# First batch's rows and turned slot embeddings made inside the attention; raw logits kept bank by bank

### What is the reference?

```python
# B, T, C = 2, 2048, 256; 8 experts of 128 slots; f32
h = layernorm(x) * (1 + ca) + sa
x = x + ga * attention(h)              # one head, key j kept if j >= i - 16
h = layernorm(x) * (1 + cb) + sb
# soft mixture
xn = rms_norm(h, gamma_x)
se = rms_norm(slot_embeds, gamma_slot)                 # [8, 128, 256]
logits = einsum('bsd,etd->bset', xn, se)
dispatch = softmax(logits, axis=1)                     # over the 2048 rows
slots = einsum('bsd,bset->betd', xn, dispatch)
processed = gelu(slots @ w1) @ w2
combine = softmax(logits.reshape(b, s, e * t), axis=-1)  # over the 1024 slots
x = x + gb * einsum('bnd,bsn->bsd', processed, combine)
# second layer: a state-space block with 8 heads, and an expert-choice mixture
```

### Which lines change?

In the attention, the normalised rows of batch 0 are written into the key and value slot that batch 1 does not use, two row tiles at a time in steps 24 to 31: VectorE modulates, ScalarE squares, VectorE clamps, GpSimd raises to the power, VectorE scales. The slot embeddings are scaled earlier (steps 17 to 24), and turned and split in four jobs in steps 27 to 30. The mixture starts with four turns into different PSUM banks. Raw logits are copied out of each bank by ScalarE as soon as it is full; maxima are taken from the copy bank by bank, and exponentials from the copy; the next expert's logits wait for one bank at a time. Many of the mixture's buffers get places over those of the attention. Cut to its core:

```diff
         kbb, sgn = by_two(keys0[:, 1, GW:GW + C]), keys0[:, 1, GW + C:2 * GW]
+        m.area_at, m.seh_at = kh_at, hs_at
+        m.seh = nc.alloc_sbuf_tensor_at("o_seh", [P, CH, NS], FR, offset=hs_at)
+        m.sel = nc.alloc_sbuf_tensor_at("o_sel", [P, CH, NS], FR, offset=q_at)
+        tiles_of = lambda v, k: [v[:, k, i * C:(i + 1) * C] for i in range(2)]
+        m.xn = [v[:, i, :] for v in (vals0, vals1) for i in range(GT)] + [t for v in (keys0, keys1) for k in range(CH) for t in tiles_of(v, k)]
+        gx, ssx = m.mod[:, 1, GA, :], m.tmp[:, 0:NTB]
         part, top, lifted, nmax = sb("b_part", [P, 2, NG]), sb("b_top", [P, 2]), sb("b_lifted", [P, 2]), sb("b_nmax", [P, 2])
...
         GATED_AT = 2
-        SQUARES_AT = 17
+        SQUARES_AT, HALF_AT, TURN_AT = 9, 19, 27
+        pairs_at = {24: [0], 25: [1], 26: [2], 27: [3], 28: [4, 5], 29: [6, 7]}
+
+        def pairs_of(n):
+            return pairs_at.get(n, [])
         def jobs_of(n):
...
                     out += [("q", p, o) for o in range(CH)] + [("v", p, o) for o in range(GT // 2)]
-            return out
+            return out + [("e", j // 2, j % 2) for j in range(2 * CH) if n == TURN_AT + j]
         def probs_of(n):
...
                 nc.gpsimd.tensor_tensor(m.x[:, group, :], m.x[:, group, :], over(m.vrow[:, GROUPS[p][0]], GT), ALU.add).then_inc(s["rowed"], 1)
-            half_gpsimd()
-            pool.wait_ge(s["clamped"], 1)
-            nc.gpsimd.tensor_tensor(ss[:], ss[:], m.neghalf[:, 0:E], ALU.pow).then_inc(s["se_powed"], 1)
+            for q in range(NTB // 2):
+                pool.wait_ge(s["row_clamped"], q + 1)
+                nc.gpsimd.tensor_tensor(ssx[:, 2 * q:2 * q + 2], ssx[:, 2 * q:2 * q + 2], m.neghalf[:, 0:2], ALU.pow).then_inc(s["row_powed"], 1)
         @block.tensor
...
                     last = nc.tensor.transpose(dst[:, k * P:(k + 1) * P], hs[:, p % 2, k, o * P:(o + 1) * P], m.ident[:])
+                last.then_inc(s["t_ready"], 1)
+
+            def turn_embeddings(job):
+                _, k, half = job
+                dst = free(job)
+                pe.wait_ge(s["embedded"], E)
+                for i in range(GT):
+                    last = nc.tensor.transpose(dst[:, i * P:(i + 1) * P], m.se[:, half * GT + i, k * P:(k + 1) * P], m.ident[:])
                 last.then_inc(s["t_ready"], 1)
...
                         act.wait_ge(s["s_ready"], blocks_to[last_user[p - 2] + 1])
-                    nc.scalar.activation(qh[:, p % 2, o, :], src, ACT.Identity, bias=m.qb[:, o:o + 1]).then_inc(s["hi_done"], 1)
+                    nc.scalar.activation(qh[p % 2][:, o, :], src, ACT.Identity, bias=m.qb[:, o:o + 1]).then_inc(s["hi_done"], 1)
                 elif kind == "v":
                     if GROUPS[p][0] and slot(p) < NG:
                         act.wait_ge(s["pv_done"], probs_to[NTB])
                     t = slot(p) * GT + o * 2
                     nc.scalar.copy(vh[:, t:t + 2, :].rearrange("p t c -> p (t c)"), src).then_inc(s["hi_done"], 1)
+                elif kind == "e":
+                    if p == 0 and o == 0:
+                        act.wait_ge(s["weighed"], NGR)
+                        act.wait_ge(s["t_ready"], at["k", NGR - 1, CH - 1] + 1)
+                    nc.scalar.copy(m.seh[:, p, o * GW:(o + 1) * GW], src).then_inc(s["hi_done"], 1)
                 else:
...
                     nc.scalar.activation(junk[:], m.se[:, e], ACT.Square, accum_out=ss[:, e:e + 1]).then_inc(s["squared"], 1)
+                for q in pairs_of(n - 1):
+                    for t in (2 * q, 2 * q + 1):
+                        act.wait_ge(s["row_normed"], t + 1)
+                        if t:
+                            act.wait_ge(s["row_squared"], t)
+                        nc.scalar.activation(junk[:], m.xn[t], ACT.Square, accum_out=ssx[:, t:t + 1]).then_inc(s["row_squared"], 1)
                 for job in probs[EARLY:]:
...
                 elif kind == "q":
-                    nc.vector.scalar_tensor_tensor(out=ql[:, p % 2, o, :], in0=src, scalar=m.qb[:, o:o + 1], in1=qh[:, p % 2, o, :].bitcast(F32),
+                    nc.vector.scalar_tensor_tensor(out=ql[p % 2][:, o, :], in0=src, scalar=m.qb[:, o:o + 1], in1=qh[p % 2][:, o, :].bitcast(F32),
                                                    op0=ALU.add, op1=ALU.subtract).then_inc(s["lo_done"], 1)
                 elif kind == "v":
                     t = slot(p) * GT + o * 2
                     two = lambda v: v[:, t:t + 2, :].rearrange("p t c -> p (t c)")
                     nc.vector.tensor_tensor(two(vl), src, two(vh).bitcast(F32), ALU.subtract).then_inc(s["lo_done"], 1)
+                elif kind == "e":
+                    if p == 0 and o == 0:
+                        dve.wait_ge(s["s_ready"], blocks_to[last_user[NGR - 2] + 1])
+                    cols = slice(o * GW, (o + 1) * GW)
+                    nc.vector.tensor_tensor(m.sel[:, p, cols], src, m.seh[:, p, cols].bitcast(F32), ALU.subtract).then_inc(s["lo_done"], 1)
                 else:
...
                 dve.wait_ge(s["se_powed"], 1)
-                nc.vector.scalar_tensor_tensor(out=m.se[:, e], in0=m.se[:, e], scalar=ss[:, e:e + 1], in1=gamma[:], op0=ALU.mult, op1=ALU.mult)
+                nc.vector.scalar_tensor_tensor(out=m.se[:, e], in0=m.se[:, e], scalar=ss[:, e:e + 1], in1=gamma[:],
+                                               op0=ALU.mult, op1=ALU.mult).then_inc(s["embedded"], 1)
+
+            def modulate(q):
+
+                dve.wait_ge(half_powed, 1)
+                for t in (2 * q, 2 * q + 1):
+                    nc.vector.scalar_tensor_tensor(out=m.xn[t], in0=m.x[:, t, :], scalar=m.mean[:, t:t + 1], in1=m.mod[:, 0, CB, :],
+                                                   op0=ALU.subtract, op1=ALU.mult).then_inc(s["row_centred"], 1)
+                for t in (2 * q, 2 * q + 1):
+                    dve.wait_ge(s["row_centred"], t + 1)
+                    nc.vector.scalar_tensor_tensor(out=m.xn[t], in0=m.xn[t], scalar=m.rstd[:, t:t + 1], in1=m.mod[:, 0, SB, :],
+                                                   op0=ALU.mult, op1=ALU.add).then_inc(s["row_normed"], 1)
+
+            def clamp(q):
+                dve.wait_ge(s["row_squared"], 2 * q + 2)
+                nc.vector.tensor_scalar(ssx[:, 2 * q:2 * q + 2], ssx[:, 2 * q:2 * q + 2], 1e-24, None, ALU.max).then_inc(s["row_clamped"], 1)
+
+            def rows_normed(q):
+                dve.wait_ge(s["row_powed"], q + 1)
+                dve.wait_ge(s["gx_done"], 1)
+                for t in (2 * q, 2 * q + 1):
+                    nc.vector.scalar_tensor_tensor(out=m.xn[t], in0=m.xn[t], scalar=ssx[:, t:t + 1], in1=gx,
+                                                   op0=ALU.mult, op1=ALU.mult).then_inc(s["row_done"], 1)
             stats(0)
...
                     low(job)
+                for q in pairs_of(n - 2):
+                    rows_normed(q)
                 if n >= 0:
                     update(n)
+                for q in pairs_of(n - 1):
+                    clamp(q)
+                for q in pairs_of(n):
+                    modulate(q)
                 for p in range(1, NGR):
...
                     weights_low(1)
-                if n == SQUARES_AT + E - 2:
+                if n == HALF_AT:
                     half_vector()
+                    dve.wait_ge(s["gx_in"], 16)
+                    nc.vector.tensor_scalar(gx, gx, float(C) ** 0.5, None, ALU.mult).then_inc(s["gx_done"], 1)
                 if n == SQUARES_AT + E - 1:
                     slot_scales()
-                if SQUARES_AT + E <= n < NT - 1:
+                if SQUARES_AT + E <= n < SQUARES_AT + 2 * E:
                     slot_embeddings(n - SQUARES_AT - E)
-                    if n == NT - 2:
-                        for e in range(n - SQUARES_AT - E + 1, E):
-                            slot_embeddings(e)
 HID = 4 * C
...
         NH = NTB // 2
-        def staged(g):
-
-            return pT[:] if g % 2 == 0 else pL[:, HALF:T].rearrange("p (k n) -> p k n", k=CH)
+        upper_half = pL[:, HALF:T].rearrange("p (k n) -> p k n", k=CH)
+
+        def staged(b, g):
+
+            return (pT[:], upper_half)[g % 2] if b else (pT[:], pO[:], upper_half, pT[:])[g]
+
+        def bank(b, et, g):
+
+            return (b * E + et) * NG + g + 1
         turn_at = {q: q + 1 for q in range(PAIRS - 1)}
...
                     dve.wait_ge(s["y_ready"], b * E)
-                nc.vector.tensor_tensor(xTl[:, :, cols], staged(g), xTh[:, :, cols].bitcast(F32), ALU.subtract).then_inc(s["xT_low"], 1)
+                nc.vector.tensor_tensor(xTl[:, :, cols], staged(b, g), xTh[:, :, cols].bitcast(F32), ALU.subtract).then_inc(s["xT_low"], 1)
             def maxima(b, et):
                 n = b * E + et + 1
-                dve.wait_ge(s["l_ready"], n)
-                nc.vector.reduce_max(nmax[:, et % 2:et % 2 + 1], pL[:], axis=AX).then_inc(s["max_done"], 1)
+                for g in range(NG):
```

(139 more changed lines are left out.)

42 lines of the change are left out of this document (18 added, 24 removed).

### Where does the old version spend its time?

One profiled execution on the slowest core, in us unless ns is written; L12 is line 12 of the kernel. 1 busy time (PEld: TensorE's weight loads), 2 busy tenths in 40 slices (PEclk: granted clock), 3 DMA queues, 4 the chain that ended last, 5 costly groups with the idle time before them and its releaser, 6 DMA issues. The chain is left out here.

```text
span 1868.7 us, 24809 instructions
## 1 busy us (share of the span) xinstructions
PE 1685.0 (90%) x9107; PEld 1372.1 (73%) x9107; DVE 1194.6 (64%) x2503; ACT 705.5 (38%) x1360; POOL 569.5 (30%) x430
## 2 busy tenths in 40 slices
PE   6889989957999989979982999999979999999996
PEld 4678878945886778766872788888846666888886
DVE  5776576563444454754475789999977733666663
ACT  2223333332331423332423666666620212454451
POOL 3211111000000101432152566666610021677774
PEclk9999999987999999999995999999989999999999
DMA  6000000010010000010105212222220012565653
GB/s 208 1 1 1 1 1 1 1 48 1 1 46 0 1 12 6 18 62 6 56 29 191 94 58 64 69 61 73 63 86 23 23 47 72 156 162 131 164 126 34
DMA packets 72913, 102.90 MB, mean 55 GB/s; under 512 B 14669, under 2 KB 53721, under 8 KB 72537
## 3 DMA queue, kind: packets, MB, share of 16 engines
q1 hardware_dynamic: 58840, 82.81, 13.6%
q0 software_dynamic: 12288, 17.31, 5.2%
q10 hardware_dynamic: 1664, 1.18, 0.2%
HBM read 77.19 MB, written 23.47 MB: 54 GB/s over the span
## 5 line engine op out<-in xcount | busy, mean ns | idle before, releaser
L1607 POOL DMA_INDIRECT k_xe<-rows_dram,idx x64 | 83.3, 1302 | 203.6 <-DVE idx L2396 134.6
L2461 POOL DMA_INDIRECT out<-k_eo,idx x64 | 117.2, 1832 | 75.4 <-DVE k_eo L2553 60.7
L1288 PE MATMUL d_pO<-d_xn,mod 128*128 128x256 f32 x512 | 121.5, 386 | 2.9 <-ACT mod L1168 2.9
L1333 PE MATMUL d_pO<-d_sp,d_raw 128*128 128x257 f32 x512 | 116.1, 385 | 2.6 <-ACT d_raw L1182 2.6
L1333 PEld LDWEIGHTS d_pO<-d_sp,d_raw 128*128 128x128 f32 x512 | 97.0, 192 | 17.5 <-ACT d_raw L1182 3.5
L1288 PEld LDWEIGHTS d_pO<-d_xn,mod 128*128 128x128 f32 x512 | 94.6, 192 | 17.1 <-ACT mod L1168 6.0
L61 PE MATMUL b_pO<-b_vh,b_ph 128*128 128x256 f32 x302 | 89.3, 296 | 13.0 <-DVE b_pl L601 13.0
L496 ACT ACTIVATE b_p<-b_pS,b_nmax 128x2048 f32<-128x2048 f32 (+14 forms) x32 | 40.6, 1269 | 153.2 <-DVE b_nmax L617 153.2
L62 PE MATMUL b_pO<-b_vh,b_pl 128*128 128x256 f32 x302 | 86.7, 287 | 0.0
L63 PE MATMUL b_pO<-b_vl,b_ph 128*128 128x256 f32 x302 | 86.6, 287 | 0.0
L1750 ACT ACTIVATE g_dlm<-g_cumb,g_cs 128x128 f32<-128x128 f32 x256 | 78.4, 392 | 4.9 <-DMA g_cumb<-cum_dram 4.9
(11 more groups left out here) (448 smaller groups left out, 5186.0 us busy)
## 6 DMA issues: line engine op xcount, KB each, us to landing
g_cumb<-cum_dram SPq DMA_DIRECT2D x32, 512.0 KB, 4.0
k_wf<-in_WgT SPq DMA_DIRECT2D x16, 512.0 KB
k_wf<-in_WuT SPq DMA_DIRECT2D x16, 512.0 KB
k_wf<-in_WdT SPq DMA_DIRECT2D x16, 512.0 KB
rows_dram<-h_hx SPq DMA_DIRECT2D x32, 136.0 KB, 3.6
x<-in_x SPq DMA_DIRECT2D x8, 512.0 KB, 9.6
d_w<-in_w SPq DMA_DIRECT2D x4, 1024.0 KB, 6.2
uT_dram<-d_ug SPq DMA_DIRECT2D x16, 256.0 KB, 2.4
```

What stands on the lines that cost most here:

```text
L1288: last = nc.tensor.matmul(pO[:, et % 2, 0:C], eT[g % 2][:, j * P:(j + 1) * P], xn[:, g * GT + j, :], start=g == 0 and j == 0, stop=g == NG ...
L1333: last = nc.tensor.matmul(pO[:, t % 2, 0:PW], raw[:, e, t * P:(t + 1) * P], proc[:, e, :], start=e == 0, stop=e == E - 1)
L1607: nc.gpsimd.indirect_dma_start(out=m.xe[:, e % 2, t, :], out_offset=None, in_=m.rows, in_offset=bass.IndirectOffsetOnAxis(ap=column(m, e, ...
L2461: nc.gpsimd.indirect_dma_start(out=out, out_offset=bass.IndirectOffsetOnAxis(ap=column(m, e, t), axis=0), in_=eo[:, e % 2, t, :], in_offse ...
```

### How fast was the old version?

| | |
|---|---|
| median of 3 runs | 1871.52 us (1871.41 to 1872.63) |
| profiled execution, its own time | 1870.5 us |
| span of the profile | 1868.7 us |
| TensorE (PE) busy | 1685.0 us, 90% |
| VectorE (DVE) busy | 1194.6 us, 64% |
| ScalarE (ACT) busy | 705.5 us, 38% |
| GpSimd (POOL) busy | 569.5 us, 30% |
| mean granted TensorE clock | 0.955 |

### What was predicted before the run?

The prediction took TensorE to be bound by the hand-over from attention to mixture, not arithmetic. Its terms, 35 + 6.4 - 1.9 - 3 = 36.5 us plus a little for the clock, gave 1834 us, range 1825 to 1846.

### Did it help?

Change in run time: -1.0%.

The kernel after took 1853.19 us (1852.55 to 1853.54, 4 runs) against 1871.87 us (1871.41 to 1872.63): a ratio of 0.9899, 95% interval 0.9882 to 0.9917, 18.7 us faster where 36.5 were forecast. The span of the profile went from 1868.7 to 1850.8 us.

The account below looks back on a forecast made before the run.

Parts of the forecast that it names:

- The hand-over: Batch 0, mixture's start to first transposes of exponentials: 19 us forecast against 54.2 before, 35 us gone.
- the wait of 6.4 us for the raw copy: Batch 1 in the mixture: TensorE's wait for the copy covering all four banks would vanish, 6.4 us gained.
- The two terms: Mixture gains forecast: 35 us for batch 0 before its first transposes of exponentials, 6.4 us for batch 1's raw-copy wait.
- 1.9 for the turn: Turning the slot embeddings moves from the mixture into the attention and is paid there, 1.9 us.
- most of the work stands behind an update, while TensorE runs scores: Late attention: scores cover most added VectorE work, about 20 us plus small copies, leaving 3 us of new waits.
- the 3 us of new waits: Attention: estimated TensorE waits caused by the VectorE work moved there, 3 us.
- its strongest way to a slower kernel: Last eight attention steps: late VectorE copies stall TensorE, clock falls to about 0.67; about 1880 us; chance of slower 0.03.
- The rival: Follow-up forecast, steps 27 to 30: VectorE work is too much wherever it stands; 1848 us or more; no chance given.

### Why the forecast had the direction right and the gain twice too large

**The main cause.** The change took 48.5 us out of the mixture and put 31.3 us into the attention. 26.7 of the 31.3 lie in four steps (27 to 30, 128 query rows each), those in which the slot embeddings are turned. The turn takes one of three PSUM buffers of the attention's transposes, and the buffer is free only when VectorE has made the low copy; in the change VectorE made it behind the modulation of the next row tiles. So TensorE stood before its third group of transposes of probabilities in each of these steps, 11.6 us in four waits. With nothing altered but that copy put ahead of the row work, the kernel took 1839.04 us instead of 1853.19, and these waits fell to 1.6 us: 14.2 us, most of the 17.8 us by which the gain fell short of the forecast. With the embeddings turned in the mixture instead it took 1839.00 us, although the mixture then paid 5.2 us more.

**The hand-over: right, and a little better than forecast.** The forecast was 19 us from the mixture's start to its first transposes of exponentials, where it had been 54.2; it came to 15.3, since both passes of logits ran at the full clock, 5.5 us each and not the 7.0 read before. For batch 1 the wait of 6.4 us for the raw copy was forecast to go; 9.5 us went. The second pass of logits behind that wait had run partly at the lower clock, 8.4 us from 700.34 to 708.73, and now follows without a gap. The two terms gave 48.5 us where 41.4 were forecast; the attention took 31.3 where 4.9 were forecast (1.9 for the turn, 3 for waits). So 7.1 us more than forecast in the mixture hid part of a miss of 26.4 us in the attention. What of the batch 0 gain comes from the rows made early and what from the banks freed singly, no run separates.

**The step that failed: "most of the work stands behind an update, while TensorE runs scores", and the 3 us of new waits put down for it.** The work did stand behind an update. But the new turn of the embeddings and the transposes of the probabilities come ahead of the scores in TensorE's order, and with a fourth user of three buffers the transposes themselves depend on VectorE. The forecast checked that VectorE had time free (34.6 us in 80), which was true: in the four steps it was busy 42.41 us, less than their old length of 49.19. The new waits were put at 3 us; TensorE's idle time in these four steps alone was 16.7 us. Steps 25 and 26, which had one pair of row tiles in front of them and no turn of embeddings, grew by nothing, and there the forecast's picture held.

**What the clock added.** The forecast had named the mechanism itself, as its strongest way to a slower kernel, which had a chance of 0.03: late VectorE copies stall TensorE in all of the last eight steps, and the clock falls. In part that happened, in four of the eight: the granted clock was 1.00 in the four steps before and 1.00, 0.90, 0.92 and 0.80 after, and TensorE's busy time rose by 10.1 us for 2.4 us of new work. Behind a wait of 2.15 us, score matmuls that had been 0.23 us apart came 0.43 us apart, which is the lower of the two levels, 1.2 instead of 2.4 GHz. The Trainium skill, "TensorE: Matmul & The Clock Gate", What's actually happening, says that the throttled clock is the default and that activity releases it; this trace agrees so far as the clock was 1.00 in steps 25 and 26, where TensorE stood still for 0.5 us in all, and below 1.00 in steps 28 to 30, where it stood still for 2.7, 5.8 and 6.0 us; in step 27, with 2.2 us, it was still 1.00.

**What is left.** With the copy first, steps 29 and 30 still grew by 3.8 and 4.8 us. They stand behind two pairs of row tiles, 3.2 us of VectorE ahead of the low copies of the probabilities. With one pair a step as well they grew by 2.2 each, so the doubling cost about 4 us; that kernel was no faster (1842.82 us): in its profiled execution a pair that had moved to step 22 ran into GpSimd's work, and step 23 grew by 5.6 us. With the row work moved to earlier steps and the copy left in its place, steps 28 to 30 grew by 1.1 to 1.2 us, which is the price of a turn with no row work in front. Another 5.3 us came up to step 24, and stays open: 2.0 of it lie in step 13, ahead of the scaling of the slot embeddings (steps 17 to 24), and other runs with the same instructions up to step 21 had lost 4.4 to 7.3 us by then. One piece can be read: in step 19 one scaling took 1.74 us instead of 0.48 beside a GpSimd operation, and the step grew by 0.9 us.

**The rival.** That VectorE simply had too much to do in the last steps would have left the time at 1848 us or more with the copy first; it fell to 1839.04. But the amount counts in one form: how much stands ahead of a copy that TensorE waits for. And the row work is not free in fuller steps: moved to earlier ones it took the time to 1846.15 us only, since the growth up to step 24 rose from 5.3 to 15.1 us.

### What carries over to other kernels?

Work moved under another stage's free time is priced by what stands right behind it in the in-order queue of its engine, not by the busy share: ask which copy comes later by it, which buffer that copy frees, and what the fast engine has queued behind that buffer. A new user of a small ring of buffers ties the engine that fills it to the engine that empties it; put its copy first in the emptier's order. Here putting one copy first in each of four steps was worth 14.2 us, as much as taking the turn of the embeddings out of the attention again.

### What did the runs show of the hardware?

Passes of VectorE over two inputs in SBUF were held up while GpSimd worked on SBUF. With the row work spread to one pair a step, two passes of 128x256, 0.88 us together elsewhere, took 4.28 us beside two GpSimd operations of 2.40 and 2.54 us, the first of which had begun before them, and ended 0.3 us after the second. In the change itself one such pass took 1.74 us instead of 0.48 beside a GpSimd operation of 2.36 us, and again ended 0.3 us after it. The Trainium skill, "SBUF — State Buffer", SBUF: two separate sides, says that the pair of ports which VectorE and GpSimd share is an exclusive lock for a whole instruction, also for a VectorE instruction with two SBUF inputs against a GpSimd operation that reads SBUF; this trace agrees.
